# Rows of B and C of a selective scan: read back from DRAM over all partitions, instead of spread by TensorE

**Profiler page.** How to read it: one execution, slowest core, us unless ns; L and a number is a source line. 1 busy time by engine, 2 the same in 40 slices (tenths; PEclk the granted TensorE clock), 3 DMA queues, 4 the chain that set the end, 5 groups by cost and what they waited for, 6 DMA issues and landing times. The chain is left out here.

```text
span 24349.8 us, 323417 instructions
## 1 busy us (share of the span) xinstructions
PE 18008.6 (74%) x87247; PEld 5814.4 (24%) x87247; DVE 15959.1 (66%) x13769; ACT 15431.6 (63%) x23094; POOL 14658.2 (60%) x7857
## 2 busy tenths in 40 slices
PE   6777878787877867777777777777777777777777
PEld 4242433334242411111111111111111111111111
DVE  3333333333333348888888888888888888888888
ACT  4545555564545556667667666666666666666666
POOL 0202111120202138888888888888888888888888
PEclk8888889898888977777777777777777777777777
DMA  0202121120202120000000000000000000000000
GB/s 22 67 19 67 28 52 43 38 56 23 67 19 67 28 71 6 7 7 7 7 7 8 6 7 6 7 6 7 6 7 7 6 7 6 7 6 8 6 7 7
DMA packets 275793, 508.48 MB, mean 21 GB/s; under 512 B 118216, under 2 KB 179152, under 8 KB 265808
## 3 DMA queue, kind: packets, MB, share of 16 engines
q1 hardware_dynamic: 208560, 457.33, 7.6%
q0 software_dynamic: 65536, 33.78, 0.8%
HBM read 146.06 MB, written 33.55 MB: 7 GB/s over the span
## 5 line engine op out<-in xcount | busy, mean ns | idle before, releaser
L1550 POOL TENSOR_TENSOR hc<-hs,cb 128x1024 f32<-128x1024 f32 x4104 | 9620.8, 2354 | 1975.6 <-DVE hs L1611 1118.7
L1611 DVE TENSOR_TENSOR_SCAN hs<-PSM,carry,drive 128x512 f32<-128x512 f32 x8208 | 9931.8, 1267 | 593.1 <-ACT PSM L1334 591.9
L1153 PE MATMUL PSM<-hc,ident_m 64*64 64x512 f32 x32808 | 5912.9, 801 | 1090.7 <-POOL hc L1550 1090.6
L1334 ACT ACTIVATE PSM<-dt_,a_neg 128x512 f32<-128x512 f32 x8208 | 5495.2, 690 | 1429.0 <-DVE hs L1611 1403.5
L1599 DVE TENSOR_TENSOR drive<-dtx,PSM 128x1024 f32<-128x1024 f32 x2566 | 3104.8, 1210 | 1810.8 <-PE PSM L1138 1679.3
L1340 ACT COPY cb<-PSM 128x512 f32<-128x512 f32 x4104 | 2393.1, 583 | 2707.1 <-PE PSM L1144 1343.8
L1560 POOL TENSOR_TENSOR drive<-dtx,bb 128x1024 f32<-128x1024 f32 x1539 | 3620.9, 2353 | 0.0
L1144 PE MATMUL PSM<-bcp,sel_m 96*128 96x512 bf16 x4104 | 1875.0, 457 | 1673.3 <-ACT cb L1340 1660.3
L1138 PE MATMUL PSM<-bcp,sel_m 96*128 96x512 bf16 x4105 | 1961.6, 478 | 1236.2 <-DVE drive L1599 1184.5
L519 POOL COPY scratch<-wcur 96x7840 f32<-96x7840 f32 x32 | 215.0, 6719 | 4194.1 <-DVE Gs L638 4194.1
L507 ACT ACTIVATE Gs<-PSF,b1sp,sp_f 128x1024 f32<-128x1024 f32 x1536 | 1793.1, 1201 | 1298.5 <-PE PSF L383 1298.2
(11 more groups left out here) (193 smaller groups left out, 17703.4 us busy)
## 6 DMA issues: line engine op xcount, KB each, us to landing
scratch<-wmix SPq DMA_DIRECT2D x2560, 80.0 KB
wmix<-in_wsp_dram SPq DMA_DIRECT2D x32, 1200.0 KB, 5.3
scratch<-h SPq DMA_DIRECT2D x480, 80.0 KB
bcp<-pieces SPq DMA_DIRECT2D x780, 32.0 KB, 1.8
shuf<-x_dram SPq DMA_DIRECT2D x528, 32.0 KB
u<-shuf SPq DMA_DIRECT2D x260, 64.0 KB, 2.0
scratch<-in_x_dram SPq DMA_DIRECT2D x8, 2048.0 KB, 8.0
scratch<-in_x_dram SPq DMA_DIRECT2D x256, 64.0 KB
```

The lines of the kernel that those rows point to most:

```text
L1153: m = nc.tensor.matmul(PS[cols, YB + a, :], ident_m[rows, rows], hc[rows, q % 4, dh, :], start=False, stop=False, skip_group_check=True, t ...
L1334: nc.scalar.activation(decay(q, dh), dt_[:, dh, :], ACT.Exp, scale=a_neg[:, q % SB, 2 * (q // SB) + dh:2 * (q // SB) + dh + 1]).then_inc(a ...
L1550: nc.gpsimd.tensor_tensor(hc[:, q % 4, :, :], hs[:, q % 4, :, :], cb[:, q % 2:q % 2 + 1, :].to_broadcast([128, 2, TC]), ALU.mult).then_inc ...
L1611: v.tensor_tensor_scan(hs[:, q % 4, dh, :], decay(q, dh), drive[:, q % 4, dh, :], carry[:, q, dh:dh + 1], ALU.mult, ALU.add).then_inc(scan ...
```

**Old kernel.**

| | before |
|---|---|
| median of three executions | 24338.54 us (24332.58 to 24341.99) |
| the profiled execution's own time | 24351.45 us |
| its span | 24349.8 us |
| busy in the span: TensorE / VectorE / ScalarE / GpSimd | 74% / 66% / 63% / 60% |
| busy from 16000 to 20000 us: the same engines | 2909.7 / 3372.6 / 2771.1 / 3481.5 us |
| granted TensorE clock from 16000 to 20000 us, share of full speed | 0.77 |
| DMA from 16000 to 20000 us | 7 GB/s |

**Reference program.**

```python
x_dbl = jnp.einsum('bld,ed->ble', xc, x_proj_w)
dt, Bc, Cc = jnp.split(x_dbl, [DT_RANK, DT_RANK + D_STATE], axis=-1)
dt = jax.nn.softplus(jnp.einsum('blr,dr->bld', dt, dt_proj_w) + dt_proj_b)
A = -jnp.exp(A_log)

def step(h, inputs):
    dt_t, x_t, B_t, C_t = inputs
    h = h * jnp.exp(dt_t[..., None] * A) + (dt_t * x_t)[..., None] * B_t[:, None, :]
    y = jnp.einsum('bds,bs->bd', h, C_t)
    return (h, y)
...
y = ys.transpose(1, 0, 2) + xc * D
y = y * jax.nn.silu(z)
return jnp.einsum('bld,ed->ble', y, out_proj_w)
```

**Modification.** TensorE no longer spreads rows of B and C. The block of 128 rows (64 of B, 64 of C) of a chunk is copied from PSUM to SBUF, stored to a DRAM buffer, and read back by DMA, two rows at a time, each over all 128 partitions, into one SBUF ring of eight rows for B and one of eight for C. SyncE issues these transfers between its others. All consumers of the rows wait for the transfers. dt x is also copied into two PSUM banks once per chunk, and VectorE's drives read it there and the B row from SBUF. The three-piece split, the selecting matrix, the copies of rows by ScalarE and the TensorE matmuls for them are gone; several steps for the next chunk stand at other units.

```diff
+GROUP = 2
+NG = NU // GROUP
+RING = 4
...
+        bcs = sb("bcs", [128, TC])
...
-        bb = sb("bb", [128, 2, TC])
+        bb = sb("bb", [128, RING * GROUP, TC])
         hs = sb("hs", [128, 4, 2, TC])
         hc = sb("hc", [128, 4, 2, TC])
-        cb = sb("cb", [128, 2, TC])
+        cb = sb("cb", [128, RING * GROUP, TC])
...
-        YB, DECAY, BBANK, CBANK, PREP = 0, 2, 5, 6, 7
+        bc_dram = nc.dram_tensor("bc_dram", [NB * NTC + 1, 128, TC], F32, kind="Internal").ap()
+
+        YB, DECAY, DTX, PREP = 0, 2, 5, 7
+        dtx_p = PS[:, DTX:DTX + 2, :]
...
-        ROWS = [0] + [i for q in range(NU) for i in rows_in_slot(q)]
+        def row_in(ring, n, q):
+
+            g = q // GROUP
+            return ring[g % RING], n * (NG // RING * 16) + (g // RING + 1) * 16
+
+        def row_of(t, q):
+            i = q % (RING * GROUP)
+            return t[:, i:i + 1, :].to_broadcast([128, 2, TC])
...
+            def store_rows(n):
+                sp.wait_ge(bc_ev, n + 1)
+                stand(sp)
+                sp.dma_start(bc_dram[n], bcs[:, :]).then_inc(bc_out, 16)
+
+            def spread(n, g):
+
+
+                if g == 0:
+                    sp.wait_ge(bc_out, (n + 1) * 16)
                     stand(sp)
-                if not isinstance(n, int):
-                    last = SB * (jb + 1)
-                    sp.wait_ge(bx_done, START + (n - 1) * NV + len([i for i in V_UNITS if i < last]))
+                used = (g - RING + 1) * GROUP
+                if used <= 0:
+                    used, m = used + NU, n - 1
+                else:
+                    m = n
+                if not (isinstance(m, int) and m < 0):
+                    sp.wait_ge(bx_done, START + m * NV + len([i for i in V_UNITS if i < used]))
                     stand(sp)
-                    sp.wait_ge(bb_copied, START + (n - 1) * NP + len([i for i in P_UNITS if i < last]))
+                    sp.wait_ge(px_done, PX0 + m * NP + len([i for i in P_UNITS if i < used]))
                     stand(sp)
-                    sp.wait_ge(c_copied, START + (n - 1) * NU + last)
+                slot = g % RING
+                for ring, t, first, arrived in [(0, bb, 0, b_in), (1, cb, NS, c_in)]:
+                    if ring == 1 and not (isinstance(m, int) and m < 0):
+                        sp.wait_ge(hc_done, HC0 + m * NU + used)
+                        stand(sp)
+                    sp.dma_start(t[:, slot * GROUP:(slot + 1) * GROUP, :],
+                                 bc_dram[n, first + g * GROUP:first + (g + 1) * GROUP, :][None, :, :].to_broadcast(
+                                     [128, GROUP, TC])).then_inc(arrived[slot], 16)
+
+            def take_result(k):
+                sp.wait_ge(fin_ready, START + k + 1)
                 stand(sp)
-                for j in (jb, 2 + jb):
-                    for p in range(PIECES):
-                        sp.dma_start(bcp[SB * p:SB * (p + 1), j, :],
-                                     pieces[SB * j:SB * (j + 1), p, :]).then_inc(blk_in[jb], 16)
-
-            def store(k, b, c):
-                sp.wait_ge(fin_ready, START + k + 1)
                 for r in range(R):
                     sp.dma_start(fo[:, r * TC:(r + 1) * TC], fin[QUAD * r:QUAD * (r + 1), :]).then_inc(fo_in, 16)
...
+            def body(b, c, before):
+
+
+                k = b * NTC + c
+                for g in range(RING, NG):
+                    spread(k, g)
+                    if g == 8 and before is not None:
+                        take_result(k - 1)
+                    if g == 11 and before is not None:
+                        store(k - 1, before, (c - 1) % NTC)
+                    if g == 14:
+                        load_tokens(k + 1, k)
+                        load_rows(k + 2, b if c + 2 < NTC else (b + 1) % NB, (c + 2) % NTC)
+                    if g == 26:
+                        store_rows(k + 1)
+                for g in range(RING):
+                    spread(k + 1, g)
...
+            store_rows(0)
+            for g in range(RING):
+                spread(0, g)
+            for c in range(NTC):
+                body(0, c, 0 if c > 0 else None)
+            with sp.Fori(0, NB - 1) as b:
+                for c in range(NTC):
+                    body(b + 1, c, b + 1 if c > 0 else b)
+            take_result(NB * NTC - 1)
+            store(NB * NTC - 1, NB - 1, NTC - 1)
...
-            def b_row(n, q):
-                before = ROWS[ROWS.index(q) - 1] if q > 0 else None
-                if before is None:
-                    pe.wait_ge(bx_done, START + n * NV)
-                elif by_pool(before):
-                    pe.wait_ge(bb_copied, START + n * NP + (P_UNITS.index(before) + 1))
-                else:
-                    pe.wait_ge(bx_done, START + n * NV + (V_UNITS.index(before) + 1))
-                if q == next(i for i in ROWS if i >= SB):
-                    pe.wait_ge(blk_in[1], (n + 1) * BLK)
-                nc.tensor.matmul(PS[:, BBANK, :], sel_m[:, q % SB, :], bcp[:, q // SB, :],
-                                 start=True, stop=True).then_inc(p_row_ready if by_pool(q) else b_ready, 1)
-
-            def c_row(n, q):
-
-                pe.wait_ge(c_copied, START + n * NU + q)
-                nc.tensor.matmul(PS[:, CBANK, :], sel_m[:, q % SB, :], bcp[:, 2 + q // SB, :],
-                                 start=True, stop=True).then_inc(c_ready, 1)
...
-                pe.wait_ge(rest_ready, n + 1)
+                pe.wait_ge(bc_ev, n + 1)
                 product([(wxd_m[:, dh, :], xs[:, dh, :]) for dh in range(2)], DTR).then_inc(dtl_mm, 1)
...
-                after = {9: (z, k, 0), 12: (z, k, 1), 21: (mean, n), 25: (var, n), 29: (spread_rstd, n),
-                         32: (conv, n, 0), 35: (conv, n, 1), 39: (bc, n), 43: (dtl_step, n), 46: (dt_step, n, 0),
-                         49: (dt_step, n, 1), 54: (softplus, n, 0), 57: (softplus, n, 1)}
+                after = {11: (z, k, 0), 14: (z, k, 1), 26: (mean, n), 29: (var, n), 32: (spread_rstd, n),
+                         35: (conv, n, 0), 38: (conv, n, 1), 42: (bc, n), 45: (dtl_step, n), 48: (dt_step, n, 0),
+                         50: (dt_step, n, 1), 55: (softplus, n, 0), 58: (softplus, n, 1)}
                 for q in range(2 * EARLY, NU):
-                    slot(k, q)
                     sums(k, q)
...
-            def c_copy(n, q):
-                act.wait_ge(c_ready, n * NU + (q + 1))
-                act.wait_ge(hc_done, n * NU + (q - 1 + HC0))
-                nc.scalar.copy(cb[:, q % 2, :], PS[:, CBANK, :]).then_inc(c_copied, 1)
 
             def keep(n, r):
                 act.wait_ge(scan_done, n * (2 * NU) + (4 * r + 4 + SCANS0))
@@ -1345,19 +1333,15 @@
                 nc.scalar.copy(carry[:, 2 * r:2 * r + 2, :],
                                hs[:, lo:lo + 2, :, TC - 1:TC].rearrange("p a b t -> p a (b t)")).then_inc(carried, 1)
 
-            def b_copy(n, q):
-                i = P_UNITS.index(q)
-                act.wait_ge(p_row_ready, n * NP + (i + 1))
-                act.wait_ge(px_done, n * NP + (PX0 + i - 1))
-                nc.scalar.copy(bb[:, i % 2, :], PS[:, BBANK, :]).then_inc(bb_copied, 1)
+            def dtx_copy(n):
+                act.wait_ge(dtx_ready, n + 1)
+                act.wait_ge(bx_done, START + n * NV)
+                nc.scalar.copy(dtx_p, dtx[:, :, :]).then_inc(dtxp_ready, 1)
...
             def unit(n, q, kept=None):
                 decays(n, q)
-                c_copy(n, q)
                 if kept is not None:
-                    keep(kept, SB - 1)
-                if q + 3 in P_UNITS:
-                    b_copy(n, q + 3)
+                    keep(kept, PAIRS - 1)
...
-            def piece0(n):
+            def bc_copy(n):
                 act.wait_ge(bc_mm, n + 1)
-                if not isinstance(n, int):
-                    act.wait_ge(blk_in[1], n * BLK)
-                nc.scalar.copy(pieces[:, 0, :], PS[:, PREP, :]).then_inc(cast0, 1)
-
-            def piece1(n):
-                act.wait_ge(rest_ready, n + 1)
-                nc.scalar.copy(pieces[:, 1, :], rest[:, :]).then_inc(cast1, 1)
+                act.wait_ge(bc_out, n * 16)
+                nc.scalar.copy(bcs[:, :], PS[:, PREP, :]).then_inc(bc_ev, 1)
 
             def dtl_copy(n):
                 act.wait_ge(dtl_mm, n + 1)
@@ -1484,6 +1463,8 @@
...
                 for q in range(2 * EARLY):
                     unit(n, q, k if q == 0 else None)
+                    if q == 0:
+                        dtx_copy(n)
                     if q > 0 and q % 2 == 0:
                         keep(n, q // 2 - 1)
...
-                after = {8: [(interleave, k, 0)], 9: [(interleave, k, 1), (residual, k, b)],
-                         10: [(z_copy, k, 0)], 11: [(interleave, k, 2)], 12: [(interleave, k, 3)],
-                         13: [(z_copy, k, 1), (deinterleave, n, 0)], 14: [(front, n, b + 1 if new_image else None)],
```

(149 more changed lines are left out.)

**Effect.** Run time went down by 6.9%.

| | before | after |
|---|---|---|
| median | 24337.33 us | 22650.58 us (22642.88 to 22658.84) |
| ratio | | 0.9307, 95% interval 0.9291 to 0.9323 |
| busy from 16000 to 20000 us: TensorE / VectorE / ScalarE / GpSimd | 2909.7 / 3372.6 / 2771.1 / 3481.5 us | 2585.8 / 3754.7 / 2343.2 / 3868.1 us |
| granted TensorE clock there, share of full speed | 0.77 | 0.71 |
| DMA there | 7 GB/s | 165 GB/s |

What follows compares the result with a forecast made beforehand. The prediction took GpSimd's 208 us a chunk in the second layer as the floor and added 10 us: 218 us, 21 us less than before. Over 64 chunks that saves 1340 us, giving 23,000 us, range 22,600 to 23,700.

Steps and rivals of the forecast that it cites:

- VectorE waits for B rows: Second layer, before VectorE's drives: 28 us idle a chunk, waiting for a B row that TensorE spreads.
- the one PSUM bank makes them late: Second layer, B rows: TensorE may spread one only after the drive before has freed the one bank; 28 us a chunk.
- the C copy cost GpSimd a third of its idle time: Second layer, GpSimd: idle 31 us a chunk, a third of it waiting for the C copy.
- ScalarE, rid of the copies, makes decays earlier: Second layer, ScalarE: without 64 C and 24 B copies decays come earlier, removing VectorE's 9 us wait ahead of scans.
- the transfers keep up: Row transfers by DMA: 64 of 512 KB per chunk, about 156 GB/s needed, against 256 GB/s for a plain load.
- 128 reads of the same 4 KB of DRAM would be slow: Row transfers: at 120 GB/s a chunk takes 280 us, the kernel some 26,950 us; chance of slower 0.10.
- The copy of dt x into PSUM: At each change of chunk: one new copy on the path, an estimated 1 to 2 us.
- a floor of 208 us for GpSimd: Second layer, per chunk: 89 GpSimd operations, two back to back in 4.67 us, need 208 us.
- 10 us for imperfect overlap: Per chunk, added to the floor: 10 us for imperfect overlap, next-chunk steps in ScalarE's order, and the switch.

**Why the prediction was right, and where its sum was off.**

**Main cause.** The kernel went from 24337 to 22651 us because VectorE and GpSimd, which set the pace of the second layer, no longer wait for rows that were handed from engine to engine one at a time. In the stretch from 12000 to 20000 us, GpSimd's idle time per chunk of 64 units fell from 31 to 6.9 us, and the chunk from 239.1 to 212.6 us; 26.5 us over 64 chunks are 1696 us, beside 1687 us measured. Of the 26.5 us, 24.1 are GpSimd's idle time; its busy time fell by 2.4 us a chunk, 1.2 of them for the third bf16 piece, which it no longer makes. It was the waiting and not the work: with 88 copies per chunk put back on ScalarE and 122 matmuls on TensorE, but nothing waiting for them, the kernel took 22790 us, 139 us more than changed.

**That VectorE waits for B rows: right. That the one PSUM bank makes them late: right in part.** The prediction took 28 us of idle time per chunk ahead of VectorE's drives as a wait for a B row, which may be spread only when the drive before has freed the bank. In the trace before, 26.4 us of it were for B rows and 1.5 us for dt x. With only the C rows moved to DRAM and the B rows left on their bank, VectorE still waited 21.5 us a chunk for them, and the kernel took 23873 us. A rival reading, that B rows came late only because C rows stood ahead of them in TensorE's program, would have put that run near 23,100 us. But in its trace the bank had been freed before VectorE began to wait in 358 of 488 waits (502 of 745 us), and in the kernel before in 363 of 494 (588 of 883 us). TensorE, which works in order, had then not yet got through what stands ahead of the row in its program: with the C rows gone, sums and steps for the next chunk. It had itself stood idle 1306 us of that run's 8000 for drives that free the bank. So bank and order of work make the wait together, and the share of each stays open.

**That the C copy cost GpSimd a third of its idle time: right for GpSimd, but not the whole cost.** With a matmul and a ScalarE copy put back ahead of GpSimd's products in the changed kernel, waiting for each other in the old order, GpSimd waited 8.1 us a chunk for the copy (10 us before), yet the kernel took 23584 us, 933 us or 14.6 us a chunk more. The rest fits ScalarE's order of work: blocked ahead of the copy, it made decays late, VectorE's wait for decays rose from 6.0 to 18.8 us a chunk, and GpSimd's wait for scans from 6.4 to 11.5 us. The stalls of the two paths overlap: the C rows' waits alone bring back 14.6 us a chunk over the 212.6 us, the B rows on their bank 19.1 us, and both together were 26.5 us.

**That ScalarE, rid of the copies, makes decays earlier: right, but worth little.** VectorE's wait for decays fell from 9.4 to 6.0 us a chunk. With 88 copies put back on ScalarE without waits it was 8.3 us, and the kernel took 22770 us, only 119 us more.

**That the transfers keep up: right.** The prediction asked for 156 GB/s and feared that 128 reads of the same 4 KB of DRAM would be slow. The trace after shows 165 GB/s with the DMA engines busy half the time, 4.1 to 4.9 us from issue to landing for 512 KB, and no wait of VectorE or GpSimd that is put down to a row. (The plain load that it compared with, 2048 KB in 8.0 us, is 262 GB/s in the units of the 156; it had 256.)

**The copy of dt x into PSUM: about right in its net price, its worth not seen.** Forecast at 1 to 2 us a chunk, it costs 3.1 us of waiting where 1.5 us was waited for dt x before, so 1.6 us more. What the prediction left out is what the copy avoids: with dt x read from SBUF, beside the B row in SBUF, the kernel took 25309 us, slower than before the change. VectorE's drives then took 2416 ns instead of 1199 ns, and GpSimd's products 2884 ns instead of 2365 ns, since either waits out the other's operation: a drive that started 0.17 us behind a GpSimd product took 3.27 us. The Trainium skill, SBUF — State Buffer, Who interferes with whom, says that a VectorE instruction with two SBUF inputs contends with a GpSimd instruction that reads SBUF, and that one with at most one SBUF input, outside the two-port modes, doesn't; these two kernels agree, 2416 ns against 1199 ns.

**The sum: 350 us too high.** The forecast was 23,000 us, 218 us a chunk: a floor of 208 us for GpSimd, and 10 us on top. Both terms were a little large, and the measured 22651 us lie near the lower end of the range, 22,600 us. GpSimd is busy 205.7 us a chunk after (7739 us over 37.6 chunks): the floor took two products in a row at 4.67 us, but in a row one starts 2.31 us after the other. The waits that stay are 6.9 us. Together 5.4 us a chunk, 346 us over 64. The term that was most off is the 10 us for imperfect overlap, which no row gave: of what stayed, GpSimd waited 6.4 us a chunk for scans, while VectorE waited 6.0 us for decays.

**What to carry to other kernels.**

When two engines share the pace and both are idle 13 to 16%, add up what each needs per round. If a third and fourth engine pass single buffers between them, look for the wait in the hand-overs: here a ring filled by an idle DMA queue removed it, though the DMA moved 165 GB/s instead of 7. An engine that works in order passes on each wait: price a copy by what stands behind it in that engine's program, not by its 583 ns (88 copies cost 119 us without waits; 64 copies and 61 matmuls with their waits cost 933 us). Before an operand moves from PSUM to SBUF on VectorE, look at whether the other operand is in SBUF and GpSimd is busy: here that alone was worth 2659 us.

**What was not expected of the hardware.**

Pairs of rows, 4 KB, each read from DRAM once for every one of 128 partitions, came in at 158 GB/s (33.5 MB per 212.6 us) in a steady state, with the DMA engines busy 50%. And a VectorE drive with both inputs in SBUF, 1.19 us when it starts ahead of a GpSimd product, took 3.27 us when it started 0.17 us behind one.
